# AdaLN transformer block: the far bias rows of the first two heads copied inside SBUF, and the head of the kernel rearranged

**Trace summary.** One profiled execution on the slowest core, in us unless ns is written; L12 is line 12 of the kernel. 1 busy time (PEld: TensorE's weight loads), 2 busy tenths in 40 slices (PEclk: granted clock), 3 DMA queues, 4 the chain that ended last, 5 costly groups with the idle time before them and its releaser, 6 DMA issues.

```text
span 143.5 us, 4117 instructions; the slowest of 8 cores (141.1 to 143.5 us)
## 1 busy us (share of the span) xinstructions
PE 130.3 (91%) x1479; PEld 79.6 (55%) x1479; DVE 111.4 (78%) x253; ACT 86.6 (60%) x267; POOL 90.5 (63%) x118
## 2 busy tenths in 40 slices
PE   6989999899999995999999999998979976998990
PEld 2343353474465563446565554734758854887990
DVE  0867979988997998599699889888566656966942
ACT  4235558748674692567569676885747451865760
POOL 1417047894895696479769759898994667253130
PEclk9999999999999999999999999999999999999999
DMA  4795899877326896961850770572000000000011
GB/s 117 210 196 177 192 194 217 195 197 157 95 62 137 187 129 188 234 202 42 183 92 3 165 126 25 123 134 55 1 5 0 5 0 0 5 2 2 7 37 37
DMA packets 11349, 14.82 MB, mean 103 GB/s; under 512 B 1408, under 2 KB 7968, under 8 KB 11328
## 3 DMA queue, kind: packets, MB, share of 16 engines
q1 hardware_dynamic: 11040, 14.33, 46.7%
q10 hardware_dynamic: 288, 0.23, 0.7%
HBM read 7.69 MB, written 0.55 MB: 57 GB/s over the span
## 4 chain that ended last, share of the span: by engine, by line
PE 52%; DVE 19%; DMA 9%; ACT 7%; issue 6%; POOL 3%; SPq 2%; POOLq 1%; DVEq 0%; ACTq 0%
DVE row_max L991 8%; PE twin L1235 5%; PE twin L1376 5%; PE twin L1365 4%; DMA op_b<-max_row 4%; DMA exp_bias<-bias_scratch 3%; PE twin L1481 3%; PE twin L1409 3%; PE twin L1410 3%; PE twin L1411 3%; PE twin L1347 2%; DVE probs L1001 2%; ACT probs L722 2%; PE twin L1475 2%; DMA far_scratch<-far_stage 2%
## 5 line engine op out<-in xcount | busy, mean ns | idle before, releaser
L581 POOL TENSOR_TENSOR probs_lo<-probs 128x512 f16<-128x512 f32 x55 | 57.0, 1049 | 17.0 <-DVE probs L1001 16.7
L722 ACT ACTIVATE probs<-twin 128x294 f32<-128x294 f32 (+2 forms) x84 | 22.8, 308 | 20.3 <-PE twin L1376 19.7
L991 DVE TENSOR_REDUCE row_max<-twin 128x2 f32<-128x1024 f32 x28 | 34.0, 1216 | 0.4 <-PE twin L1347 0.4
L1001 DVE TENSOR_TENSOR probs<-twin,exp_bias 128x218 f32<-128x218 f32 (+1 forms) x56 | 23.8, 427 | 9.4 <-ACT twin L724 8.5
L1409 PE MATMUL twin<-v_hi,probs 128*128 128x65 f16 x224 | 23.2, 195 | 0.0
L1410 PE MATMUL twin<-v_lo,probs 128*128 128x64 f16 x224 | 23.1, 193 | 0.0
L1411 PE MATMUL twin<-v_hi,probs_lo 128*128 128x65 f16 x224 | 23.0, 193 | 0.0
L1376 PE MATMUL twin<-op_b 81*128 81x512 f16 x56 | 21.3, 381 | 1.6 <-DMA op_b<-max_row 1.6
L1409 PEld LDWEIGHTS twin<-v_hi,probs 128*128 128x128 bf16 x224 | 20.4, 97 | 3.7 <-issue 2.5
L724 ACT ACTIVATE twin<-twin 128x218 f32<-128x218 f32 (+1 forms) x56 | 22.1, 394 | 0.0
L1365 PE MATMUL twin<-op_a 128*128 128x512 f16 x56 | 21.2, 379 | 0.5 <-ACT probs L722 0.3
(11 more groups left out here) (175 smaller groups left out, 310.2 us busy)
## 6 DMA issues: line engine op xcount, KB each, us to landing
op_a<-parts SPq DMA_DIRECT2D x32, 128.0 KB, 2.5
exp_bias<-bias_scratch SPq DMA_DIRECT2D x8, 308.0 KB, 5.1
op_b<-parts SPq DMA_DIRECT2D x16, 128.0 KB, 2.5
w_raw<-in_w SPq DMA_DIRECT2D x7, 256.0 KB, 7.0
w_raw<-in_w SPq DMA_DIRECT2D x2, 768.0 KB, 7.1
x<-in_x SPq DMA_DIRECT2D x1, 256.0 KB, 3.6
w_raw<-in_w SPq DMA_DIRECT2D x2, 128.0 KB, 5.3
op_b<-const_keyrows SPq DMA_DIRECT2D x1, 256.0 KB, 7.7
```

The source lines that it names most:

```text
L581: pool.tensor_tensor(probs_lo[:, o:o + S], probs[:, o:o + S], probs[:, o:o + S].bitcast(BF16)[:, 1:2 * S:2], ALU.subtract).then_inc(lo_poo ...
L722: outside = act.activation(probs[:, o + a:o + b], st_bank(kt)[:, a:b], ACT.Exp)
L991: dve.reduce_max(row_max[:, t:t + TPB + 1:TPB], s_twin(n, t)[:, :].rearrange("p (h c) -> p h c", c=S), AXX).then_inc(top_done, 2)
L1001: dve.tensor_tensor(probs[:, o + q0:o + q1], st_bank(kt)[:, q0:q1], exp_bias[:, g2 - c0:g2 - c0 - (q1 - q0):-1], ALU.mult).then_inc(band_d ...
```

**Timings so far.**

- time, 3 runs: 146.35, 144.52, 145.7 us
- the profiled execution: 145.29 us; its slowest core's span is 143.5 us (cores 141.1 to 143.5)
- granted TensorE clock, mean by core: 0.998 to 1.000
- busy: PE, DVE, POOL, ACT: 91%, 78%, 63%, 60% of the span
- 20 to 30 us: PE, DVE, DMA: 9.14 us, 10.00 us, share 0.90
- second `hT_hi` half on ACT: starts at 10.04 us after 0.66 us of waiting for DVE's `h`
- first rough score product: 12.22 us
- 3 warm-up products ahead of the exact scores: start at 20.07 us
- first exact score product: 20.73 us, with no idle time listed before it
- first exponentials near the diagonal (ACT L724): 21.67 us, 0.35 us long
- first exact scores of pair 1: 32.16 us (`op_a`) and 32.37 us (`op_b`), no idle time listed
- first `band` product of core 4: 22.40 us, after 0.39 us of waiting for the DMA of `exp_bias`

**Task.**

```python
mod = (silu(c) @ wmod).reshape(B, 6, 1, -1)
sa, ca, ga, sb, cb, gb = (mod[:, i] for i in range(6))
ga, gb = ((2 * (g >= 0) - 1) * maximum(abs(g), 0.25) for g in (ga, gb))
h = layernorm(x) * (1 + ca) + sa
# 16 heads of 64; the bias depends on key position - query position, in 32 buckets
q, k, v = (heads(h @ W) for W in (Wq, Wk, Wv))
weights = softmax(q @ k.T + rel_emb[bucket(mem_pos - ctx_pos)])
x = x + ga * ((weights @ v) @ Wo)
h = layernorm(x) * (1 + cb) + sb
# top-1 of 2 experts by a gate, and a shared expert
e = argmax(softmax(h @ gate_w.T))
x = x + gb * (relu(h @ w1[e] + b1[e]) @ w2[e] + b2[e] + relu(h @ sw1 + sb1) @ sw2 + sb2)
```

**Patch.** The far constants are made by two VectorE operations instead of five GpSimd ones. The far rows of heads 0 and 1 go from `far_stage` to `op_b` by a DMA each within SBUF. Those of the other 14 heads still go by way of DRAM, but are issued after the spreading of pair 1; the key rows are loaded for slots 0 to 3 first and for 4 to 15 later. Pair 0's `exp_bias` is issued right after its scratch has landed. The order of early loads, of the modulation and of the transposes changes; `eb_row` is computed ahead of the first high parts; `project_rest(0, 1)` goes ahead of a rough score; pair 0's first maxima are sent by ScalarE's own queue; the counts of warm-up products change from (11, 3, 2, 2, 4, 3) to (11, 2, 2, 2, 2, 5, 5). The diff, with unchanged helpers' renamed arguments left out:

```diff
 FFN_BLOCKS = (WCOLS - W1) // PAIR_COLS
-WARM_HEAD = (11, 3, 2, 2, 4, 3)
+WARM_HEAD = (11, 2, 2, 2, 2, 5, 5)
 POOL_LO = ((0, 1, 2, 3), (0, 1, 2, 3))
...
                 for h in range(HALF):
                     p = h * FAR_ROWS + r
                     select[bucket_of(-FAR if side == 0 else FAR), p] = 1
-                    masks[p, part] = 1
+                    masks[p, part] = 1 - 2 * part
                     masks[p, 2 + h] = 1
                     indicator[p] = (q <= P * j - FAR) if side == 0 else (q >= P * j + P - 1 + FAR)
     return {"fixed": np.concatenate([np.eye(P, dtype=np.float32), masks], axis=1),
...
             o = (2 * n + k) * P
             return wqk_hi[:, o:o + count * P]
+        FIRST_SLOTS = 4
+
         def pair_loaded(n, part):
             return (w_in[n] if n > 0 or part < WV else first_vo_in), 16
         def pair_split(n, part):
-            return w_lo_pool, 1 if n == 0 and part < WV else n + 2
+            return w_lo_pool, n + 1 + (n == 0 and part >= WV) * 2 + (n > 1)
         def biases_in(queue, n):
...
                 cols = slice(n * PAIR_COLS + first, n * PAIR_COLS + end)
                 sp.dma_start(w_raw[:, cols], ins["w"][:, cols]).then_inc(*pair_loaded(n, end - P))
-            def key_rows(first, end, signal):
-                sp.dma_start(op_b[M_ROW + first:M_ROW + end, :].rearrange("p (s c) -> p s c", c=2 * S)[:, :, S:2 * S],
-                             consts["keyrows"][first:end, :].unsqueeze(1).to_broadcast([end - first, H, S])
-                             ).then_inc(signal, 16)
+            def key_rows(first, end, slots, signal):
+                sp.dma_start(op_b[M_ROW + first:M_ROW + end, :].rearrange("p (s c) -> p s c", c=2 * S)[:, slots, S:2 * S],
+                             consts["keyrows"][first:end, :].unsqueeze(1).to_broadcast(
+                                 [end - first, slots.stop - slots.start, S])).then_inc(signal, 16)
             sp.dma_start(x[:, :].rearrange("p (t d) -> p t d", d=D), x_d).then_inc(x_in, 16)
+            sp.dma_start(buckets[:, :], consts["buckets"]).then_inc(buckets_in, 16)
             load_pair(0, 0, WV)
-            sp.dma_start(buckets[:, :], consts["buckets"]).then_inc(buckets_in, 16)
             sp.dma_start(indicator[:, :], consts["indicator"]).then_inc(indicator_in, 16)
             load_pair(1)
-            key_rows(1, 1 + FAR_ROWS, keyrows_in)
-            key_rows(0, 1, max_keys_in)
+            key_rows(1, 1 + FAR_ROWS, slice(0, FIRST_SLOTS), keyrows_in)
+            key_rows(0, 1, slice(0, H), max_keys_in)
+            load_pair(2)
+            sp.dma_start(wmod[:, 2 * D:], ins["wmod"][:, 2 * D:]).then_inc(wmod_rest_in, 16)
             load_pair(0, WV)
-            load_pair(2)
             load_pair(3)
-            sp.dma_start(wmod[:, 2 * D:], ins["wmod"][:, 2 * D:]).then_inc(wmod_rest_in, 16)
-
-            def max_row_in(rows, n, h):
-                o = cols_b(n, h)
-                return sp.dma_start(op_b[M_ROW:M_ROW + 1, o:o + S].rearrange("o (t c) -> o t c", c=P),
-                                    rows[h * TPB:h * TPB + TPB, :])
             def max_rows_in(n):
                 sp.wait_ge(mrow_done, n + 1)
                 for h in range(n == 0, 2):
-                    max_row_in(max_row, n, h).then_inc(mrow_in, 16)
-
+                    o = cols_b(n, h)
+                    sp.dma_start(op_b[M_ROW:M_ROW + 1, o:o + S].rearrange("o (t c) -> o t c", c=P),
+                                 max_row[h * TPB:h * TPB + TPB, :]).then_inc(mrow_in, 16)
             def spread_a_hi(n, h, signal):
                 o, first = cols_a(n, h), part(n, K_HI).start
...
                     spread_b_parts(n, h, spread_b[n % 2])
+            def far_rows_first(h):
+
+                o = cols_b(0, h)
+                sp.dma_start(op_b[FAR_ROW:B_ROWS, o:o + S],
+                             far_stage[h * FAR_ROWS:(h + 1) * FAR_ROWS, 0:S]).then_inc(far_in, 16)
+
+            sp.wait_ge(bias_row, 1)
+            sp.dma_start(bias_scratch, eb_row[:, :]).then_inc(bias_out, 16)
             sp.wait_ge(qkv_hi, nth(0, 1))
             spread_a_hi(0, 0, first_spread)
-            sp.wait_ge(far_step, 8)
-            sp.dma_start(far_scratch.rearrange("(g p) c -> p g c", g=2),
-                         far_stage[:, :].rearrange("p (g c) -> p g c", g=2)).then_inc(far_out, 16)
-            sp.wait_ge(bias_row, 1)
-            sp.dma_start(bias_scratch, eb_row[:, :]).then_inc(bias_out, 16)
-            spread_a_hi(0, 1, spread_a[0])
+            sp.wait_ge(far_step, 5)
+            far_rows_first(0)
+            far_rows_first(1)
+            sp.wait_ge(bias_out, 16)
+            biases_in(sp, 0)
             sp.wait_ge(*lo_part_done(0, 0))
             spread_a_lo(0, 0, first_spread)
-            sp.wait_ge(far_out, 16)
-            sp.dma_start(op_b[FAR_ROW:B_ROWS, :].rearrange("p (s c) -> p s c", c=2 * S)[:, :, 0:S],
-                         far_scratch.rearrange("(s p) c -> p s c", p=FAR_ROWS)).then_inc(far_in, 16)
             sp.wait_ge(*lo_part_done(0, 1))
             spread_b_parts(0, 0, first_spread)
-            sp.wait_ge(first_mrow_done, 1)
-            max_row_in(first_max_row, 0, 0).then_inc(first_mrow_in, 16)
-            sp.wait_ge(bias_out, 16)
-            biases_in(sp, 0)
+            spread_a_hi(0, 1, spread_a[0])
             spread_a_lo(0, 1, spread_a[0])
             spread_b_parts(0, 1, spread_b[0])
             max_rows_in(0)
             spread(1)
+            sp.wait_ge(far_step, 6)
+            sp.dma_start(far_scratch.rearrange("(g p) c -> p g c", g=2),
+                         far_stage[:, :].rearrange("p (g c) -> p g c", g=2)).then_inc(far_out, 16)
+            key_rows(1, 1 + FAR_ROWS, slice(FIRST_SLOTS, H), keyrows_in)
+            sp.wait_ge(far_out, 16)
+            sp.dma_start(op_b[FAR_ROW:B_ROWS, :].rearrange("p (s c) -> p s c", c=2 * S)[:, 2:H, 0:S],
+                         far_scratch.rearrange("(s p) c -> p s c", p=FAR_ROWS)[:, 2:H, :]).then_inc(far_in, 16)
             load_pair(4)
             for it in range(PAIRS):
                 if it < LAST:
...
                     mm = pool.tensor_tensor(w_lo[:, o:o + P], w_raw[:, o:o + P], w_top(o), ALU.subtract)
                 mm.then_inc(w_lo_pool, 1)
-            def far_constants():
-
-                both, lo, rows = far[:, 0:2], far[:, 2:4], far[:, 4:6]
-                pool.wait_ge(far_step, 2)
-                pool.tensor_copy(far_hi[:, :], both).then_inc(far_step, 1)
-                pool.wait_ge(far_step, 3)
-                pool.tensor_tensor(lo, both, far_hi[:, :], ALU.subtract).then_inc(far_step, 1)
-                pool.tensor_scalar(rows, far_hi[:, :], part_hi, None, ALU.mult)
-                pool.wait_ge(far_step, 4)
-                pool.tensor_scalar(both, lo, part_lo, None, ALU.mult).then_inc(far_step, 1)
-                pool.wait_ge(far_step, 5)
-                pool.tensor_tensor(rows, both, rows, ALU.add).then_inc(far_step, 1)
-
             def lo_part(n, k):
                 pool.wait_ge(proj_copied, POOL_PARTS.index((n, k)) + 1)
...
             pool.memset(ones[:, :], 1.0)
             inverse_std(0, 0)
             inverse_std(0, 1)
+            pool.wait_ge(ln[0]["xn"], TPB)
             pair_weights_lo(0, 0, WV)
-            pool.wait_ge(tables_in, 16)
-            far_constants()
+            pair_weights_lo(1)
             pair_weights_lo(0, WV)
-            pair_weights_lo(1)
             pair_weights_lo(2)
             lo_part(1, 1)
...
                 s, psum = ln[ph], LN_BANKS[ph][half]
                 act.wait_ge(s["xT"], half + 1)
-                if ph == 0 and half == 1:
-
-                    act.wait_ge(s["h32"], 1)
                 act.activation(hT_hi[:, HALVES[half]], psum[:, HALVES[half]], ACT.Identity,
                                bias=mod[:, shift:shift + 1], scale=mod[:, scale:scale + 1]).then_inc(s["hi"], 1)
             qk_weights_hi(0)
-            act.wait_ge(mod_ready, 1)
+            act.wait_ge(mod_ready, 2)
             modulate_hi(0, 0, 0, 1)
             modulate_hi(0, 1, 0, 1)
+            act.wait_ge(rel_mm, 1)
+            act.activation(eb_row[:, :], WOUT[0:H, 0:OFFS], ACT.Exp).then_inc(bias_row, 1)
             def exponentials(n, hh, kts):
                 for kt in kts:
...
             pair_hi_part(0, 0)
             pair_hi_part(0, 1)
-            act.wait_ge(rel_mm, 1)
-            act.activation(eb_row[:, :], WOUT[0:H, 0:OFFS], ACT.Exp).then_inc(bias_row, 1)
             qk_weights_hi(1)
             lo_part(0, 0)
             lo_part(0, 1)
             act.wait_ge(first_topT_done, 1)
             act.activation(first_max_row[:, :], bank[0][0:TPB, 0:P], ACT.Copy,
                            scale=-1.0 / M_SCALE).then_inc(first_mrow_done, 1)
+            act.wait_ge(first_mrow_done, 1)
+            o = cols_b(0, 0)
+            act.dma_start(op_b[M_ROW:M_ROW + 1, o:o + S].rearrange("o (t c) -> o t c", c=P),
```

(64 more changed lines are left out.)

**Outcome.** Change in run time: +3.8%.

The kernel with the change took 150.81 us, the median of 4 runs (150.18 to 151.17), against 145.72 us before: slower, ratio 1.0384, 95% interval 1.0333 to 1.0436. The profiled execution took 150.18 us; its slowest core's span is 148.4 us (cores 144.1 to 148.4).

A forecast was written before the change was run, and what follows sets the result against it. VectorE and TensorE together were taken to bound the kernel up to the first exact scores. Weighing a gain of 0 to 0.3 us, up to 0.4 us more on some cores, against a slower 147.0 us gave 145.3 us (144.0 to 146.8).

The forecast's parts named there:

- VectorE and TensorE bound the head, and DMA only touches it: Up to the first exact scores VectorE and TensorE set the time; removing the bias's wait frees next to nothing, 0.39 us on core 4.
- First maximum 0.65 us earlier, exact scores unchanged by the two added warm-up products, 0 to 0.3 us in all: In the head, the last first maximum comes 0.3 us earlier; added products (0.44 us) use that up on TensorE.
- Up to 0.4 us more on cores that had waited for exp_bias: At the head's first band product, up to 0.4 us extra gain where a core had waited for exp_bias.
- The way to slower: SyncE's far-row wait behind pair 1's spreading delays its bias and maxima; scores wait some 1.5 us: 147.0 us; over 2% slower 0.06.
- The stages after 34 us are untouched: Everything in the kernel later than 34 us was claimed to stay as before; no size of change given.

**Why the prediction was wrong.**

The forecast was 145.3 us (144.0 to 146.8); measured were 150.81 us, a ratio of 1.0384.

The main cause of the outcome: pair 1's query maxima, two transfers of 1 KB, reach `op_b` late, and all eight cores stand still for them for 2.48 to 4.53 us ahead of pair 1's `op_b` product, where they had not waited before. With those two transfers alone moved to ScalarE's queue the wait was gone on every core and the ratio fell to 1.0142. Their issue got later, and their way longer. The medians over the eight cores of each profiled execution, in us; the landing is the last update of the semaphore that TensorE waits for, and the way runs from the second transfer's issue to it:

| kernel | second maximum issued | its way | landing |
|---|---|---|---|
| before | 28.01 | 2.59 | 30.62 |
| with the change | 30.56 | 5.19 | 35.75 |
| the far rows' trip early | 29.11 | 4.98 | 34.12 |
| the same, with two tiny stores that are waited for | 32.17 | 4.05 | 37.12 |
| the same, with a second copy of the bytes instead, no wait | 29.61 | 6.85 | 36.24 |
| the change, two weight loads behind the maxima | 29.21 | 4.75 | 33.94 |
| the change, these maxima by ScalarE's queue | 27.69 | 3.01 | 30.67 |
| only the rearranged head | 27.96 | 4.37 | 32.66 |

- *The issue.* The queue waits for the landing of the far rows' store (24.82 to 28.24 us on the slowest core), and the second maximum goes out at 30.80 us; before, both went out from 27.30 to 28.60 us. With the far rows' trip issued early, so that the queue no longer waits there, the kernel took 148.77 us (1.0113). With two tiny stores and waits for them put back at that place, and no far rows there, it lost as much as with the whole change (151.97 us, 1.0381), though their standstill was longer (3.3 to 4.1 us against 1.7 to 3.2 us).
- *The way.* In the changed kernel, behind the far rows' return, two weight loads and `exp_bias`, the 1 KB took 4.36 to 5.95 us; in the kernel before, 1.62 to 3.69 us. With the trip early, a second copy of the far rows' bytes at the old place, without any wait of the queue, made it 5.96 to 8.30 us, and the kernel lost nearly as much (151.67 us, 1.0327). With the two weight loads put behind the maxima (148.28 us, 1.0136) it was 3.18 to 4.99 us; there the earlier issue gained more than the shorter way.

The Trainium skill, "DMA: Bandwidth & Descriptors", section "Queues, rings and completion order", says that SyncE and ScalarE own one queue row each on the same 16 DMA engines, that each row's ring is consumed in order, and that the engines alternate between rows packet by packet. By that rule a small transfer in ScalarE's row could pass a burst in SyncE's. No run here shows this: with ScalarE's queue the maxima were issued at 26.6 to 28.2 us, on six cores ahead of the whole burst and on two just behind its first transfer (0.08 and 0.17 us). What that run shows is that they escape the wait inside SyncE's queue. They took 1.63 to 3.91 us, and how much of this a row of their own gives stays open.

Point by point:

- *"VectorE and TensorE bound the head, and DMA only touches it"*: right. The bias now lands early, and the median first band product starts 0.17 us sooner (22.10 to 21.93 us).
- *First maximum 0.65 us earlier, exact scores unchanged by the two added warm-up products, 0 to 0.3 us in all*: right in the trace: 0.76 us for the first maximum, 0.13 us for the first exact score, 0.17 us for the band product. As time it wasn't seen: with only the head rearranged the ratio was 1.0107 (0.9988 to 1.0225).
- *Up to 0.4 us more on cores that had waited for exp_bias*: no run separates it.
- *The way to slower*, a late bias 1 and late maxima of pair 1 behind the wait for the far rows' store: the mechanism was named, with bias 1 issued "near 28 us" (29.11 us measured) and the maxima "near 30 us" (30.09 us). Two steps failed. First its size: with "some 1.5 us" of waiting the second maximum lands near 33.9 us, some 3.1 us after its issue, which is what it took in the kernel before on the slowest core. But it took 5.95 us, behind a burst that now goes out just ahead of it, and landed at 36.74 us. Second its weight: the sum of 145.3 us held nothing for it, as it was kept as an unlikely other side (0.06). The queue's own rows spoke for it: the maxima's issues ended at 28.60 us and their reader was due at 32.37 us, so an issue 2.8 us later left 1.0 us for a transfer whose neighbours in that queue took 2.5 to 7 us.
- *What the sum left out*: the granted clock. Behind the long wait it fell to 0.50 for several microseconds on six of the eight cores in the profiled execution. From pair 1's first `op_b` product to the end of the span the core that kept its clock and had no later wait took 109.35 us, the four of the same kind whose clock fell 110.86 to 111.51 us: 1.5 to 2.2 us on top of the wait. Over all eight cores that product's median start is 3.55 us later than before (32.34 to 35.89 us), and the median time from it to the end 1.0 us longer (109.93 to 110.91 us). Warm-up products in the wait kept the clock at 1.00 on seven cores, and three of these without a later wait took 109.45 to 109.67 us. The kernel's time did not fall with them (151.45 us), since pair 1's maxima landed 0.9 us later in the median and the slowest core waited 2.36 us for pair 3's maxima and lost its clock there.
- *"The stages after 34 us are untouched"*: false for the same reason; pair 1's first `op_b` product starts at 34.74 to 37.22 us instead of 31.23 to 32.64 us, and the lower clock lasts until shortly before 42 us on the slowest core.

Still open: what the ratio of 1.0142 with ScalarE's queue is made of (all cores wait 0.18 to 1.89 us for pair 1's `exp_bias`), and whether the rearranged head costs anything: of its four runs two took 145.83 and 146.38 us, as the kernel before does, and two 148.04 and 148.26 us. Its trace shows waits of 0.48 to 1.17 us for pair 1's maxima on four cores, and of 0.36 to 1.67 us for pair 3's on six. The same wait at pair 3 stands in the kernel before (0.97 and 1.56 us on two cores) and in the changed one (0.39 to 1.84 us on three), so it is a second place where little slack is left.

**What to carry to other kernels.**

Before you move a transfer within the one queue that issues almost everything, write down for each small transfer behind it when it is issued, what bulk stands ahead of it, and when its reader needs it. Here the smallest slack decided, not the stage that was relieved. A wait inside an issuing queue delays everything behind it, and then releases it as a burst. Short transfers that the next product needs belong ahead of bulk loads or in another engine's queue, and fixing one wait shows the next in line (here `exp_bias`, 1.89 us).

**What the runs showed of the hardware.**

- The way of a 1 KB transfer from issue to landing grew with what was issued just ahead of it in the same queue. It was 1.62 to 3.69 us in the kernel before; 4.36 to 5.95 us in the changed one, directly behind 224 KB of far rows, two loads of 256 KB and 308 KB of `exp_bias`; and 5.96 to 8.30 us with another copy of the far rows' bytes ahead of the loads, where its issue was only 0.5 us later than without them.
- In the kernel with the change the granted clock fell to 0.50 behind the wait on six cores, which had idled 2.74 to 4.53 us, and stayed at 1.00 on the two that had idled 2.48 and 3.15 us; a 512-column product took 0.63 us instead of 0.38 us at the lower level.
- The fall cost a core 1.5 to 2.2 us up to the end of its span (110.86 to 111.51 us against 109.35 us from the same product on). Filling some 3 us of such a wait with products of zeros held the clock on seven of eight cores; three of them took 109.45 to 109.67 us, but the kernel's time stayed where it was, as other transfers came late.
